# Folded projection weights and a reordered front in a language-model tower on eight cores

### Which function is being tuned?

```python
feat = concat(token columns, variable columns, running sums)         # 37 features
h = scale * (gelu((layernorm(feat) * gamma + beta) @ W1 + b1) @ W2 + b2)  # h0, [B, 512, 192]

x = layernorm(h)                                                     # no gain, no offset
B_sel, C_sel = split(x @ W_bc)                                       # [.., 16] each
delta = softplus(x @ W_dt @ W_dtp + b_dt)
delta = soft_clamp(delta * rsqrt(mean(delta**2) + 1e-6) * rms_scale)
half = 0.5 * delta * A                                               # A = -exp(A_log)
A_bar, B_bar = (1 + half) / (1 - half), sqrt(delta) * B_sel / (1 - half)
state = scan over time of A_bar * state + B_bar * 0.5 * (x + x_prev)
h = h + sum(C_sel * state) + D_param * x

xq = round(clip(layernorm(h) / mean(alpha_a1), -8, 7))
wq1, wq2 = round(clip(w1 / alpha_w1, -8, 7)), round(clip(w2 / alpha_w2, -8, 7))
hq = round(clip(clip(gelu(xq @ wq1 * alpha_w1 * a1 + b1), -10, 10) / a2, -8, 7))
out = h + hq @ wq2 * alpha_w2 * a2 + b2
```

### Which lines change?

Since x is a layer norm without gain, x @ W = rstd * (h0 - mean) @ W. The kernel now subtracts its row mean from each row of `[W2; b2] * scale`, multiplies `W_dt` by `W_dtp` once, and forms `wf` = centred `[W2; b2]` times `[W_dt W_dtp, W_bc]`, so `hidT @ wf` is the projection but for rstd. VectorE then multiplies it by rstd and adds `b_dt` (`delta_input`). The transposes of x, `project` and `project_delta` of before go; C is transposed by itself (`turn_c`). Batch 1's masks and normalised features move to GpSimd (`running`, `normalize_features`), as do batch 0's `weigh_soft` and the scaling of the feed-forward weights. The clip and rounding of these weights move into the loop, on ScalarE and VectorE; batch 1's layer norm moves there too. On TensorE, batch 0's features are turned ahead of batch 1's running sums, and those stand ahead of batch 0's hidden layer.

```diff
+            def copy_fold(_):
+                act.wait_ge(fold_mm, 1)
+                nc.scalar.copy(wcat_lo[:, 0:D], v_ps[:, 1, 0:D])
+                nc.scalar.copy(wcat_hi[:, 0:D], v_ps[0:DH, 1, D:2 * D])
+                nc.scalar.copy(w2cT_lo, v_ps[:, 0, P:P + H + 1])
+                nc.scalar.copy(w2cT_hi, v_ps[0:DH, 0, 2 * P:2 * P + H + 1]).then_inc(k_folded, 1)
...
+            def raise_weight(part):
+
+                raw = (wraw_lo[:, :], wraw_hi[:, :], w2raw[:, :, :])[part]
+                act.wait_ge(k_prep, part + 1)
+                nc.scalar.activation(raw, raw, ACT.Relu, bias=-QN).then_inc(k_raised, 1)
+
+            def round_weight(part):
+                raw = (wraw_lo[:, :], wraw_hi[:, :], w2raw[:, :, :])[part]
+                act.wait_ge(k_clipped, part + 1)
+                nc.scalar.activation((wq1_lo[:, :], wq1_hi[0:DH, :], wq2[:, :, :])[part], raw, ACT.Copy,
+                                     bias=QN - MAGIC).then_inc(k_ffn, 1)
...
+            running(LAST)
+            rstd_of_features(LAST)
+            normalize_features(LAST)
+            rstd_of_h0(0)
+            scale_weight(0)
+            scale_weight(1)
+            weigh_soft(0)
+            rstd_of_h0(LAST)
+            scale_weight(2)
...
+                    ("dve", 1): (("normalize_h0", 1),),
+                    ("dve", 3): (("sum_bc", 0), ("sum_bc", 1)),
+                    ("act", 28): (("raise_weight", 0),),
+                    ("act", 29): (("raise_weight", 1),),
+                    ("act", 32): (("round_weight", 0),),
+                    ("act", 33): (("round_weight", 1),),
+                    ("act", 36): (("raise_weight", 2),),
+                    ("act", 41): (("round_weight", 2),),
+                    ("dve", 30): (("clip_weight", 0),),
+                    ("dve", 31): (("clip_weight", 1),),
+                    ("dve", 38): (("clip_weight", 2),),
...
+            def delta_input(b):
+
+                dve.wait_ge(k_attn, 16 * ATTN_LOADS)
+                dve.wait_ge(rstd2_done, 2 * (b + 1))
+                for a in range(2):
+                    dve.wait_ge(pre_mm, 2 * b + a + 1)
+                    for j in range(2):
+                        last = nc.vector.scalar_tensor_tensor(step_in[b][:, 2 * a + j, :], bank_pair[:, a, j, 0:D],
+                                                              rstd2[b][:, 2 * a + j:2 * a + j + 1], b_dt_row[:, :], ALU.mult, ALU.add)
+                    last.then_inc(pre_done, 1)
...
-                            (features, 0), (statistics_of_features, 0), (fold_bias, 0), (normalize_features, 0),
-                            (running, 1), (invert_alpha_w2, 0), (features, 1), (statistics_h0, 0), (statistics_of_features, 1),
-                            (scale_weight, 0), (normalize_h0, 0), (clip_weight, 0), (normalize_features, 1), (round_weight, 0),
-                            (copy_xT_hi, 0), (scale_weight, 1), (clip_weight, 1), (round_weight, 1), (scale_weight, 2),
-                            (scale_abias, 0), (ffn_scales, 0), (statistics_h0, 1), (softplus, 0), (weigh_soft, 0), (normalize_h0, 1),
-                            (delta, 0), (sum_bc, 0), (copy_xT_hi, 1), (clip_weight, 2), (log_delta, 0), (round_weight, 2),
...
                             (features, 0), (statistics_of_features, 0), (fold_bias, 0), (normalize_features, 0),
+                            (features, 1), (statistics_of_features, 1), (scale_abias, 0), (ffn_scales, 0), (statistics_h0, 0),
+                            (delta_input, 0), (normalize_h0, 0), (statistics_h0_last, 0), (softplus, 0),
+                            (statistics_h0_last, 1), (copy_c, 0), (delta, 0), (delta_input, 1), (log_delta, 0),
...
+            def fold(_):
+
+                pe.wait_ge(k_pool, POOL_ALL)
+                pe.wait_ge(k_centred, 4)
+                nc.tensor.transpose(v_ps[:, 0, P:P + H + 1], w2c[:, 0:P], ident[0:H + 1, 0:H + 1])
+                nc.tensor.transpose(v_ps[0:DH, 0, 2 * P:2 * P + H + 1], w2c[:, P:D], ident[0:H + 1, 0:H + 1])
+                pe.wait_ge(k_fold, 16 * FOLD_LOADS)
+                nc.tensor.matmul(v_ps[:, 1, 0:D], wdtT[:, 0:P], wdtp, start=True, stop=True)
+                nc.tensor.matmul(v_ps[0:DH, 1, D:2 * D], wdtT[:, P:D], wdtp, start=True, stop=True).then_inc(fold_mm, 1)
...
             def project(b):
 
-                pe.wait_ge(k_attn, 16 * ATTN_LOADS)
...
+                pe.wait_ge(wf_done, 1)
+                pe.wait_ge(k_spread, 1)
+                after(pe, bc_done, b)
+                for j in range(JB):
+                    last = nc.tensor.matmul(bank_pair[:, j // 2, j % 2, :], hidT[b][:, j * P:(j + 1) * P], wf[:, :],
+                                            start=True, stop=True)
...
+            for step, b in ((variables, 0), (variables, 1), (keep_warm, 2), (running_sums, 0), (fold, 0),
+                            (spread_alpha, 0), (idle_front, 8), (turn_xhat, 0), (running_sums, 1), (hidden, 0),
+                            (fold_embedding, 0), (idle_front, 2), (embed, 0), (project, 0), (turn_xhat, 1), (idle_front, 5),
+                            (hidden, 1), (idle_late, 6), (embed, 1), (turn_c, 0), (project, 1), (add_neighbours, 0),
+                            (idle_late, 22), (turn_c, 1), (idle_late, 4), (turn_lnd, 0)):
                 step(b)
```

More of the change, by code:

```diff
@@ L176, in lm_tower_kernel @@
         xT_hi = each("xT_hi", [P, S])
-        bcdtT = each("bcdtT", [XR + 1, S])
+        cT = each("cT", [N, S])
         bc = each("bc", [P, JB, 2 * N])
@@ L212, in lm_tower_kernel @@
         vid_b = [e[0:NV, 2 * BATCH + b, :].bitcast(i32) for b in range(BATCH)]
+        wdtT = abar[0:R, 0, 0:D]
+        wdtp = abar[0:R, 1, 0:D]
+        wcat_lo, wcat_hi = abar[:, 2, 0:XW], abar[0:DH, 3, 0:XW]
+        w2cT_lo, w2cT_hi = abar[:, 4, 0:H + 1], abar[0:DH, 4, P:P + H + 1]
+        step_in = [t.rearrange("p k t -> p (k t)")[:, 0:JB * D].rearrange("p (j d) -> p j d", j=JB)
+                   for t in (abar[:, AR - 2:AR, :], e[:, ER - 2:ER, :])]
         root = soft
@@ L267, in lm_tower_kernel @@
         xsum_mm = sem("xsum_mm")
[L268 to L272, removed]
-        pre_mm = sem("pre_mm")
+        k_fold = sem("k_fold")
+        k_centred = sem("k_centred")
+        fold_mm = sem("fold_mm")
+        k_folded = sem("k_folded")
+        wf_mm = sem("wf_mm")
+        wf_done = sem("wf_done")
+        pre_mm = sem("pre_mm")
+        pre_done = sem("pre_done")
+        c_mm = sem("c_mm")
+        c_turned = sem("c_turned")
+        c_turned_last = sem("c_turned_last")
+        specials_done = sem("specials_done")
+        mask_last = sem("mask_last")
+        run_last = sem("run_last")
+        xhat_last = sem("xhat_last")
+        k_prep = sem("k_prep")
+        k_raised = sem("k_raised")
+        k_clipped = sem("k_clipped")
         bc_done = sem("bc_done")
@@ L579, in skip_sum, with running @@
                 pool.tensor_tensor(skip[b][:, :, :], skip[b][:, :, :], h0[b][:, :, :], ALU.add).then_inc(skip_done, 1)
-            for step, b in ((rstd_of_h0, 0), (rstd_of_features, 1), (rstd_of_h0, 1)):
-                step(b)
+            def running(b):
+                pool.wait_ge(gathered[b], 16 * JB)
+                pool.wait_ge(specials_done, 2)
+                pool.tensor_scalar(run[b][:, :, 0], feat[b][:, :, 0], 0.0, None, ALU.is_gt).then_inc(mask_last, 1)
+                pool.wait_ge(mask_last, 1)
+                pool.tensor_tensor(run[b][:, :, 0], run[b][:, :, 0], special[b][:, :], ALU.mult).then_inc(mask_last, 1)
+                pool.wait_ge(mask_last, 2)
+                pool.tensor_tensor(run[b][:, :, 1], feat[b][:, :, 1], run[b][:, :, 0], ALU.mult).then_inc(mask_last, 1)
+                pool.wait_ge(mask_last, 3)
+                pool.wait_ge(var_done, b + 1)
+                pool.tensor_tensor(
+                    run[b][:, :, 2:2 + 2 * NF].rearrange("p j (a f) -> p j a f", a=2),
+                    feat[b][:, :, NT:NT + NF].unsqueeze(2).broadcast_to([P, JB, 2, NF]),
+                    run[b][:, :, 0:2].unsqueeze(3).broadcast_to([P, JB, 2, NF]), ALU.mult)
+                pool.tensor_tensor(
+                    run[b][:, :, 2 + 2 * NF:CW].rearrange("p j (a f) -> p j a f", a=2),
+                    select[b][:, :, NF:SEL].unsqueeze(2).broadcast_to([P, JB, 2, NG]),
+                    run[b][:, :, 0:2].unsqueeze(3).broadcast_to([P, JB, 2, NG]), ALU.mult).then_inc(run_last, 1)
@@ new lines, in _, with scale_weight @@
+            raw = wraw_lo[:, :], wraw_hi[:, :]
+            def scale_weight(part):
+                if part == 2:
+                    pool.wait_ge(k_inverse, 2)
+                    pool.wait_ge(k_down_load, 16)
+                    pool.tensor_tensor(w2raw[:, :, :], w2raw[:, :, :], raw2_row[:, :].unsqueeze(1).broadcast_to([P, FC, D]),
+                                       ALU.mult).then_inc(k_prep, 1)
+                    return
+                pool.wait_ge(k_up_load, 32)
+                pool.wait_ge(k_spread, 1)
```

(90 more changed lines are left out.)

212 lines of the change are left out of this document (95 added, 117 removed).

### What did one profiled run look like?

The page is one execution under the profiler, slowest core; times in us unless marked ns, Lnnn a source line. Parts: engine busy times, 40 slices in busy tenths (PEclk is TensorE's granted clock), DMA queues, the critical chain, the costliest instruction groups (busy, mean ns, idle before and its releaser), DMA issues.

```text
span 163.1 us, 2882 instructions; the slowest of 8 cores (159.1 to 163.1 us)
## 1 busy us (share of the span) xinstructions
PE 140.7 (86%) x1003; PEld 117.3 (72%) x1003; DVE 132.0 (81%) x274; ACT 108.8 (67%) x220; POOL 99.0 (61%) x96
## 2 busy tenths in 40 slices
PE   7699979499989988888999999769878999979570
PEld 3275839375756966788999999769877898967350
DVE  6730765999899699998998998999399649997793
ACT  3011262026966997999999999997844387296960
POOL 5874000700200699999999999998999933743100
PEclk9956999969999999999999999969999999999998
DMA  1541680000620000022212210221120000000302
GB/s 18 134 44 19 182 281 18 0 0 8 182 75 12 0 2 2 20 75 72 72 28 64 64 64 16 72 81 52 42 56 15 0 0 6 0 0 0 101 0 96
DMA packets 8019, 8.05 MB, mean 49 GB/s; under 512 B 2802, under 2 KB 5348, under 8 KB 8004
## 3 DMA queue, kind: packets, MB, share of 16 engines
q1 hardware_dynamic: 7460, 7.82, 16.8%
q0 software_dynamic: 256, 0.03, 0.8%
q10 hardware_dynamic: 288, 0.01, 0.1%
HBM read 7.00 MB, written 0.85 MB: 48 GB/s over the span
## 4 chain that ended last, share of the span: by engine, by line
PE 42%; DVE 23%; ACT 17%; POOL 6%; issue 6%; DMA 3%; DVEq 0%; SPq 0%; ACTq 0%; POOLq 0%
PE banks L1508 14%; PE banks L1530 8%; POOL w L390 6%; DMA vint<-in_var_int 3%; PE banks L1368 3%; ACT w L828 3%; PE banks L1349 2%; ACT abar L819 2%; PE banks L1344 2%; PE banks L1358 2%; PE banks L1538 2%; DVE e L1211 2%; DVE up L1327 2%; DVE up L1255 1%; DVE banks L1211 1%
## 5 line engine op out<-in xcount | busy, mean ns | idle before, releaser
L1508 PE MATMUL banks<-bidiag,w 128*128 128x129 f32 (+1 forms) x384 | 51.7, 281 | 5.6 <-DVE e L1211 4.0
L1508 PEld LDWEIGHTS banks<-bidiag,w 128*128 128x128 f32 x384 | 47.6, 195 | 9.1 <-issue 3.3
L612 POOL TENSOR_TENSOR e<-e,c_wide 128x512 f32<-128x512 f32 x32 | 40.9, 1314 | 5.8 <-DVE e L1211 5.8
L1211 DVE TENSOR_TENSOR_SCAN e<-banks,abar 128x512 f32<-128x512 f32 x32 | 38.6, 1209 | 4.8 <-PE banks L1508 3.3
L390 POOL TENSOR_TENSOR w<-s,bc 128x768 f32<-128x768 f32 x18 | 27.5, 1540 | 10.2 <-DVE w L384 10.1
L1530 PE MATMUL banks<-ident,e 128*128 128x128 f32 x192 | 27.9, 278 | 2.5 <-DVE lnd L1231 2.5
L1530 PEld LDWEIGHTS banks<-ident,e 128*128 128x128 f32 x192 | 22.9, 144 | 2.6 <-DVE lnd L1231 2.6
L1211 DVE TENSOR_TENSOR_SCAN banks<-banks,abar 128x512 f32<-128x512 f32 x16 | 19.4, 1213 | 1.2 <-PE banks L1508 0.9
L828 ACT ACTIVATE w<-s,bc 128x192 f32<-128x192 f32 x48 | 17.8, 442 | 0.9 <-PE banks L1508 0.9
L555 POOL TENSOR_SCALAR rstd<-mv 128x4 f32<-128x4 f32 x4 | 0.8, 194 | 25.3 <-DVE mv L974 15.0
L819 ACT ACTIVATE abar<-xT_lo,abias 128x512 f32<-128x512 f32 x16 | 11.4, 711 | 0.1
(11 more groups left out here) (227 smaller groups left out, 262.9 us busy)
## 6 DMA issues: line engine op xcount, KB each, us to landing
c_wide<-c_rows SPq DMA_DIRECT2D x32, 128.0 KB, 2.9
out_h<-xn SPq DMA_DIRECT2D x4, 192.0 KB, 2.0
w2raw<-in_ffn_w2T SPq DMA_DIRECT2D x1, 576.0 KB, 7.5
e<-in_var_ids SPq DMA_DIRECT2D x2, 256.0 KB
wraw_lo<-in_ffn_w1T SPq DMA_DIRECT2D x1, 384.0 KB, 4.1
aa_row<-in_alpha_a SPq DMA_DIRECT2D x1, 384.0 KB, 6.6
wraw_hi<-in_ffn_w1T SPq DMA_DIRECT2D x1, 192.0 KB, 4.7
feat<-in_tok_table,tok_sb POOLq DMA_INDIRECT x8
```

The costliest lines, as they stand in the source:

```text
L612: pool.tensor_tensor(e[:, tile % ER, :], e[:, tile % ER, :], c_wide[:, group % CR, :], ALU.mult).then_inc(weighed_by_pool, 1)
L1211: nc.vector.tensor_tensor_scan(e[:, tile % ER, :] if r < TG - 1 else v_bank(tile), v_bank(tile), abar[:, tile % AR, :], 0.0, ALU.add, ALU. ...
L1508: last = nc.tensor.matmul(v_bank(tile)[:, j * P:j * P + cols], w[:, group % WR, j, r].rearrange("p a d -> p (a d)"), bidiag[:, 0:cols], st ...
```

### How fast was the old version?

| | |
|---|---|
| time, median of 3 runs | 166.24 us (165.23 to 168.46) |
| the profiled execution's own time | 164.86 us |
| span of its slowest core (core 3) | 163.1 us |
| TensorE busy, granted clock of core 3 | 140.7 us (86%), 0.955 |
| VectorE busy | 132.0 us (81%) |
| ScalarE busy | 108.8 us (67%) |
| GpSimd busy | 99.0 us (61%) |
| chain that ended last | PE 42%, DVE 23%, ACT 17%, POOL 6% |

### What did the forecast say?

The prediction took the kernel to be bound by batch 0's engine-to-engine chain to the first block of scan weights: 7 us saved less 2.5 in the loop gives 4.5, 166.2 - 4.5 = 161.7; predicted 161.5 us, between 158 and 165.

### Did it help?

Slower: a run takes 4.4% more time than it did.

The changed kernel took 172.59 us (median of 4 runs, 172.42 to 174.45) against 165.74 us for the kernel before (164.88 to 168.46): a ratio of 1.044, 95% interval 1.031 to 1.057. It is 6.9 us slower where 4.5 us faster was forecast.

What follows compares the result with a forecast made beforehand.

Steps and rivals of the forecast that it cites:

- The fold shortens batch 0's chain: Front, batch 0: raw projection comes straight from the hidden layer, removing the round trip of normalisation, eight transposes and two projections.
- The first w block 7 us sooner: End of the front: batch 0's first block of scan weights should end near 47 us instead of 54.3.
- The statistics of h0, put 2 us later: Front, VectorE: alpha sums now stand ahead of these statistics, at 27.88 us before, making them about 2 us later.
- From them to the min/max of batch 0: Front: pow about 1.4 us, one scaling about 1.4, Exp and Ln 0.9 each; softplus min/max near 36, not 43.
- From the min/max to the end of the first w block: Front: 11.4 us before; rms_scale multiply on GpSimd about 1 us longer, dropping the weight clip returns part.
- its 54.3 us: Front, kernel before: end of batch 0's first w block, 52.38 + 1.91, the start for the forecast saving.
- The loop takes 2.5 us back: Scan loop: 2.5 us charged in all for the work added on ScalarE and VectorE, against 7 saved.
- VectorE's moved steps: Scan loop: three clips, batch 1's normalisation and the two sums, about 4 us added on VectorE.
- GpSimd's first w blocks: After the first w block: GpSimd's w blocks, 9.36 us, were to follow unchanged.
- TensorE keeps its clock: Whole kernel: TensorE keeps its order and clock, so nothing more to take or add.
- ScalarE's six passes, 5.5 us: Scan loop: six passes over weights on ScalarE, four of 768 columns and two of 1152, about 5.5 us.
- The way to the other side: Scan loop: extra 9.5 us land whole against 7 saved, about 168.7 us; slower by over 2%: 0.07.

### Why was the prediction wrong?

**The main cause.** The change moves steps of VectorE from the front, where GpSimd was mostly idle, to places between scans, where GpSimd multiplies almost without pause; with both operands in SBUF, or as passes over SBUF weights, they wait there for GpSimd's instructions. One clip of 128 x 768 took 2.90 to 3.82 us there, behind a wait of about 1 us for ScalarE; moved two tiles later, where GpSimd was idle but for four columns, it took 0.55 us, and the kernel fell from 172.59 to 168.93 us. With that, a load, a min/max and two sums moved, and all work kept, it took 166.25 us, level with the kernel before (166.20). By the lengths alone, an estimate, about 7.7 of the 11.5 us that the loop lost are such lengthening: 2.5 in the min/max, 0.6 in the multiply behind it, 1.6 in the two sums and 3.0 in the first clip (medians of the cores, less what the same steps took before). The rest is the moved steps' own length and waits for ScalarE, less 1.1 us won back between scans 5 and 31.

The Trainium skill says in "SBUF — State Buffer", section "Who interferes with whom", that "A DVE instruction with two SBUF inputs contends with a GpSimd instruction that reads SBUF", and that one in a two-port mode does so too, the later one blocking. The traces agree: a min/max pair with two SBUF inputs took 1.00 us beside an idle GpSimd and 3.49 us beside its w blocks, and the kernel before, with one input in PSUM, took 0.99 us beside the same blocks. By that section the later instruction waits for the earlier one. The 128 x 768 clip waited longer, and the measurement decides: it got through only when GpSimd had nothing more queued, after two or three of its instructions.

**The fold shortens batch 0's chain: right.** Statistics of h0 to first w block fell from 24.2 to 18.0 us in the median of the cores. The prices of the pow (1.03), the scaling (1.39; the forecast's 1.4 was its own guess, from no row) and ScalarE's Exp and Ln (1.17 and 0.92) held.

**The first w block 7 us sooner: too much.** It was 3.3 us sooner in the median (46.8 against 50.1), and the first scan 4.0. Three terms missed. The statistics of h0, put 2 us later, came 3.0 later. From them to the min/max of batch 0 about 6 us were forecast, and 8.0 passed. The path forecast went over GpSimd's power, one scaling on VectorE and ScalarE; but batch 0's layer norm stands ahead of the min/max on VectorE, and it took 2.86 us instead of 1.25 behind GpSimd's scaling of the feed-forward weights, so on the slowest core VectorE came 2.1 us after ScalarE was done (on three cores ScalarE, held by batch 1's hidden layer, was as late). The forecast gave GpSimd this scaling and did not ask whom it would meet. From the min/max to the end of the first w block 11 us were forecast, and 11.8 passed; there the first product for the tanh inputs took 1.75 us beside the scaling of the third weight block, and 0.95 before.

For the first term there is a cause on some cores: VectorE waited for d_row, a load that the change put behind the alphas' loads (it stood behind the first feed-forward weights before, too) and that shares a semaphore with the constants, which VectorE now needs some 10 us earlier. The wait was 4.51 us on the slowest core, 2.3 to 3.1 on three others and nothing on four. With that load put ahead the first scan came 1.2 us sooner and the kernel took 171.29 us; the size is not sharp, as the first scan's median differed by 0.9 us between runs that left the front alone. The prediction also took its 54.3 us from the slowest core before, whose first w block began 2.3 us behind the median core's.

**The loop takes 2.5 us back: this is the step that failed.** It took 11.5 us (2.9 + 3.6 - 1.1 + 4.5 + 1.7 - 0.1 from the first scan to the end). The prediction priced VectorE's moved steps at what they had cost in the front, about 4 us, and ScalarE's at 5.5, and charged 2.5 of the 9.5, since VectorE had 7.6 us idle in 45; no row gives the 2.5. The price and the discount were wrong. Batch 1's min/max was not counted at all, since its line stayed at the same tile; but its second operand moved from PSUM to SBUF, and it took 3.49 instead of 0.99 us. The two products over B * C took 0.75 and 1.26 us where 0.21 is their length alone. And idle time elsewhere in the loop gave back little: scans 5 to 31 took 1.1 us less than before. GpSimd's first w blocks, said to follow unchanged at 9.36 us, took 9.98.

**TensorE keeps its clock: wrong, and no run shows that it cost anything.** It fell to 0.90 to 0.93. On the slowest core it was low where TensorE had stood idle 5.46 us behind VectorE's long steps, and 16 matmuls then took 3.81 us. With 44 idle matmuls in the gap they took 2.05 us, and the kernel 172.24 us, within the spread of its runs. The kernel with the four moves above, level with the one before, had a clock of 0.904 to 0.951.

**ScalarE's six passes, 5.5 us: the size was right** (0.83 us four times, 1.15 twice, 5.6 in all; the forecast's own rate of 0.86 us for 768 columns would have given 6.0). What they cost is in part shown: with the clips out of GpSimd's way scans 32 to 40 stayed 2.8 us longer than before. VectorE's wait for ScalarE at the quantising of batch 0 rose there from 2.66 to 4.26 us, with ScalarE busy throughout, and the clips' own lengths are 1.8 us; the two together are above 2.8, as VectorE's short waits for TensorE went. No run took the passes away alone.

**The way to the other side**, in which the added steps land whole in the loop and the kernel takes 168.7 us, had the right direction and not the mechanism: it too used their lengths beside an idle GpSimd, and so came out 3.9 us too low.

### What carries over to other kernels?

Before moving a VectorE step, list what GpSimd runs at the new place and whether all of the step's operands will be in SBUF; price it at what is left of GpSimd's instruction in flight plus its own length, and for a long pass over SBUF at all that GpSimd has queued, not at what it took where it was. Ask the same of steps that stay: work given to GpSimd can lengthen VectorE's steps beside it. Where an operand moves from PSUM to SBUF, every later reader has to be priced again, even if its line stays where it is. When a load changes its place in the queue, look at who else waits on its semaphore.

### What was not expected of the hardware?

- A clip of 128 x 768 issued 0.2 us into a GpSimd instruction of 1.47 us did not get through when that ended, but only after the following one of 1.26 us as well: 2.90 us for 0.55 of work. On the other seven cores it waited through what was left of one and two more, 3.13 to 3.82 us. Each time it ended 0.42 us after the last of them, when GpSimd had nothing queued. With the four moves together it met one instruction of 1.29 us, with 0.09 us free behind it, and took 1.52. Shorter instructions, such as the min/max pair and the layer norm's 128 x 192 passes, got in between GpSimd's back-to-back blocks.
- The granted clock fell to half in a stretch of the loop after a 5.46 us gap, 3.81 us for 16 matmuls against 2.05; the time of the kernel did not follow.
- Moving a step out of GpSimd's way can bring the next one into it: with the min/max moved ahead of the first scan, the layer norm behind it went from 1.26 to 3.58 us.
